# Moving the expert weight pieces between stages of GpSimd's program

### What is the reference?

```python
x = x + cross_attention0(layernorm(x), ctx, mask, fside)   # 16 heads, 256 keys per sequence
x = x + self_attention(layernorm(x))                       # 16 heads, head width 16 + 32 rotated
x = x + feed_forward(layernorm(x))                         # 8 experts, all of them for every token
x = x + cross_attention1(layernorm(x), ctx)
x = x + state_space(layernorm(x))                          # a scan over the 64 tokens
# the last step: grouped-query attention with rope ("la" in the kernel), then a mixture of experts
h = x + attention(rms_norm(x, norm1_w), Wq, Wk, Wv, Wo)
def moe(x, ...):
    topv, topi = jax.lax.top_k(x @ router_w + router_b, 2)
    comb = einsum(softmax(topv), one_hot(topi, 8))
    h1 = einsum('bsd,edf->ebsf', x, W1) + b1               # W1, W2: 8 x 256 x 1024
    h2 = einsum('bsd,edf->ebsf', x, W2) + b2
    eo = einsum('ebsf,efd->ebsd', h2 * silu(h1), W3) + b3  # W3: 8 x 1024 x 256
    return einsum('bse,ebsd->bsd', comb, eo)
return h + moe(rms_norm(h, norm2_w), ...)
```

### Which lines change?

GpSimd's 96 pieces are spread anew: 24 in sa (two a step), none in ffn, 34 in xa1, 22 in la (two in each of the first ten steps), four between la and the scatter of the rows, two right after the scatter, and ten in the experts' stage, two after each of the adds of blocks 0 to 4. SyncE's stores and loads are put in the same order. In the diff `PIECES` is 12, `EXPERTS` 8, `INNER_STEPS` 12, `SEQS` 16 and `BLOCKS` 23.

```diff
--- before.py
+++ after.py
@@ -393,11 +393,12 @@
         PREV = {"xa0": "ln", "sa": "xa0", "ffn": "sa", "xa1": "ffn", "ssm": "xa1", "rope": "ssm", "la": "rope"}
         ORDER = ["ln", "xa0", "sa", "ffn", "xa1", "ssm", "rope", "la", "moe"]
         RUN = ORDER
-        SA_PIECES = 3 * INNER_STEPS
-        XA1_PIECES = SA_PIECES + 6
+        XA1_PIECES = 2 * INNER_STEPS
         XA1_STEPS = SEQS + 1
         LA_PIECES = XA1_PIECES + 2 * XA1_STEPS
-        LA_EXTRA = EXPERTS * PIECES - LA_PIECES - INNER_STEPS
+        LA_EXTRA = 10
+        ROUTE_PIECES = LA_PIECES + INNER_STEPS + LA_EXTRA
+        BLOCK_PIECES = ROUTE_PIECES + 4
         w_parts, x_rows = t["w_parts"], t["x_rows"]
 
 
@@ -513,19 +514,23 @@
             load_expert(1)
             announce_expert(0)
             announce_expert(1)
-            for c in range(LA_PIECES, EXPERTS * PIECES):
+            for c in range(LA_PIECES, ROUTE_PIECES):
                 pass_piece(c)
 
             hold(sp, G["la"]["summed_up"], TILES)
             sp.dma_start(t["out"][0:TOKENS, :].rearrange("(i p) n -> p i n", p=P),
                          x[:, :].rearrange("p (i n) -> p i n", n=D)).then_inc(x_stored, 16)
             sp.dma_start(t["out"][TOKENS:TOKENS + P, :], x[:, 0:D]).then_inc(x_stored, 16)
+            for c in range(ROUTE_PIECES, BLOCK_PIECES):
+                pass_piece(c)
             hold(sp, G["la"]["xt"], TILES)
             load_expert(2)
             announce_expert(2)
             sp.wait_ge(scattered, 16 * 2 * TILES)
             for b in (FAST, 0, 1, FAST + 1, 2, FAST + 2, FAST + 3):
                 sp.dma_start(block_in[:, b, :], x_rows[b * BLOCK:(b + 1) * BLOCK, :]).then_inc(rows_in[b], 16)
+            for c in range(BLOCK_PIECES, EXPERTS * PIECES):
+                pass_piece(c)
             for s in range(2):
                 sp.wait_ge(piece_stored[s], 16 * EXPERTS * PIECES // 2)
             sp.wait_ge(routed, 2)
@@ -1628,7 +1633,7 @@
                         own = row_part(i).bitcast(F16)[:, 0:2 * D]
                         pool.tensor_tensor(own[:, D:], xn[:, :], own[:, 0:D], ALU.subtract).then_inc(g["row_lo"].sem, 1)
                     if st == "sa":
-                        pieces = range(3 * k, 3 * k + 3)
+                        pieces = range(2 * k, 2 * k + 2)
                     else:
                         first = LA_PIECES + k + min(k, LA_EXTRA)
                         pieces = range(first, first + 1 + (k < LA_EXTRA))
@@ -1684,15 +1689,10 @@
                 pool.sem_inc(tables, 1)
                 chain.restart()
 
-                for c in range(SA_PIECES, SA_PIECES + 2):
-                    split_piece(c % 2, c // 2)
                 for i in range(TILES):
                     hold(pool, G["ffn"]["rstd"], i)
                     inverse_root(G["ffn"], i, 1, mv_pair[:, 2 * (i % 4) + 1:2 * (i % 4) + 2], "stats", "rstd",
                                  rstd_pair[:, i % 4:i % 4 + 1])
-                    if i < 4:
-                        c = SA_PIECES + 2 + i
-                        split_piece(c % 2, c // 2)
                     if i in (4, 6):
                         cross("xa1", opening=(i - 4) // 2)
                     chain.restart()
@@ -1742,6 +1742,8 @@
             if "la" in RUN:
                 inner("la")
 
+            for c in range(ROUTE_PIECES, BLOCK_PIECES):
+                split_piece(c % 2, c // 2)
             hold(pool, G["la"]["row_lo"], TILES)
             pool.wait_ge(cleared, 16)
             pool.wait_ge(routed, 3)
@@ -1749,6 +1751,8 @@
                 for rank in range(2):
                     pool.indirect_dma_start(x_rows[:, :], bass.IndirectOffsetOnAxis(ap=slots[:, 2 * i + rank:2 * i + rank + 1], axis=0),
                                             row_part(i), None).then_inc(scattered, 16)
+            for c in range(BLOCK_PIECES, BLOCK_PIECES + 2):
+                split_piece(c % 2, c // 2)
             pool.wait_ge(x_stored, 32)
             for b in range(BLOCKS):
                 pool.wait_ge(out_taken, b + 1)
@@ -1756,6 +1760,8 @@
                     pool.wait_ge(added, 16 * b)
                 pool.indirect_dma_start(t["out"][:, :], bass.IndirectOffsetOnAxis(ap=row_of[:, b % 4:b % 4 + 1], axis=0),
                                         block_out[:, b % 2, :], None, compute_op=ALU.add).then_inc(added, 16)
+                for c in range(BLOCK_PIECES + 2 + 2 * b, min(BLOCK_PIECES + 4 + 2 * b, EXPERTS * PIECES)):
+                    split_piece(c % 2, c // 2)
 
 
         @block.vector
```

### Where does the old version spend its time?

The page is one execution under the profiler, slowest core; times in us unless marked ns, Lnnn a source line. Parts: engine busy times, 40 slices in busy tenths (PEclk is TensorE's granted clock), DMA queues, the critical chain, the costliest instruction groups (busy, mean ns, idle before and its releaser), DMA issues.

```text
span 915.2 us, 22512 instructions
## 1 busy us (share of the span) xinstructions
PE 796.8 (87%) x7813; PEld 589.1 (64%) x7813; DVE 533.9 (58%) x1448; ACT 428.7 (47%) x1495; POOL 469.0 (51%) x674
## 2 busy tenths in 40 slices
PE   5898998796987988899998868788689999999996
PEld 4776776685875434677776657666565565665664
DVE  3677787564874444688787477689453243332332
ACT  1777777244551442576667212588412333333322
POOL 5656664247666864887775158546735112112112
PEclk9999999997997999999999999999989999999999
DMA  6128321565555221555534420414273285155112
GB/s 215 44 73 268 98 76 44 203 197 173 155 168 165 69 92 58 186 174 161 168 111 155 171 108 1 138 58 131 92 243 112 69 261 169 29 163 173 19 13 24
DMA packets 65613, 115.01 MB, mean 126 GB/s; under 512 B 6368, under 2 KB 22496, under 8 KB 64992
## 3 DMA queue, kind: packets, MB, share of 16 engines
q1 hardware_dynamic: 59120, 106.29, 35.8%
q0 software_dynamic: 4080, 5.15, 3.4%
q10 hardware_dynamic: 2304, 2.13, 0.9%
HBM read 78.99 MB, written 34.55 MB: 124 GB/s over the span
## 4 chain that ended last, share of the span: by engine, by line
PE 59%; DVE 15%; ACT 7%; issue 6%; POOL 5%; DMA 5%; SPq 1%; POOLq 0%; DVEq 0%; another core or an unknown queue 0%; ACTq 0%
PE ps L992 5%; PE ps L673 5%; PE ps L1153 5%; PE ps L1155 4%; PE ps L1154 4%; ACT probs L1328 4%; PE ps L689 3%; PE ps L551 3%; DVE probs L1858 2%; DMA piece_in<-in_w 2%; PE ps L1177 2%; PE ps L713 2%; PE ps L1165 2%; PE ps L1179 2%; PE ps L1178 2%
## 5 line engine op out<-in xcount | busy, mean ns | idle before, releaser
L1757 POOL DMA_INDIRECT out_x<-vbuf,kbuf x23 | 35.9, 1560 | 176.0 <-ACT vbuf L1445 170.1
L1523 POOL TENSOR_TENSOR piece_out<-piece_in,piece_out 128x512 f16<-128x512 f32 x96 | 115.0, 1198 | 7.7
L2331 DVE TENSOR_TENSOR probs<-ps,ctx_t 128x512 f32<-128x512 f32 x46 | 29.6, 686 | 127.1 <-PE ps L1155 127.1
L1522 POOL CAST piece_out<-piece_in 128x512 f16<-128x512 f32 x96 | 62.1, 647 | 39.7 <-DMA piece_in<-in_w 38.9
L673 PE MATMUL ps<-pack_const,probs 128*128 128x128 f32 x512 | 74.3, 277 | 5.1 <-issue 3.6
L551 PE MATMUL ps<-ones 128*128 128x256 f16 x491 | 66.5, 295 | 10.0 <-DMA pack_const<-in_const 9.4
L1153 PE MATMUL ps<-arena,qbuf 128*128 x184 | 70.0, 380 | 1.3 <-ACT qbuf L1438 1.3
L673 PEld LDWEIGHTS ps<-pack_const,probs 128*128 128x128 f32 x512 | 56.8, 140 | 21.5 <-issue 15.6
L1154 PE MATMUL ps<-arena,qbuf 128*128 x184 | 69.7, 379 | 0.0
L1155 PE MATMUL ps<-arena,qbuf 128*128 x184 | 69.7, 379 | 0.0
L1269 ACT ACTIVATE probs<-probs,mx 128x256 f32<-128x256 f32 x128 | 63.1, 498 | 3.5 <-DVE mx L1858 3.5
(11 more groups left out here) (321 smaller groups left out, 2168.0 us busy)
## 6 DMA issues: line engine op xcount, KB each, us to landing
piece_in<-in_w SPq DMA_DIRECT2D x96, 256.0 KB, 2.9
w_parts<-piece_out SPq DMA_DIRECT2D x96, 256.0 KB, 2.0
arena<-w_parts SPq DMA_DIRECT2D x8, 3072.0 KB, 12.9
ctx_t<-in_ctx SPq DMA_DIRECT2D x32, 256.0 KB, 2.9
x_rows<-piece_out SPq DMA_DIRECT2D x1, 2990.0 KB, 12.5
qbuf<-x_rows ACTq DMA_DIRECT2D x16, 130.0 KB, 2.7
arena<-in_ffn SPq DMA_DIRECT2D x1, 2068.0 KB, 9.7
mask_i<-in_mask SPq DMA_DIRECT2D x32, 64.0 KB, 2.7
```

The costliest lines, as they stand in the source:

```text
L1523: pool.tensor_tensor(both[:, PIECE:], src, both[:, 0:PIECE], ALU.subtract).then_inc(piece_split, 1)
```

### How long did it take before?

| | |
|---|---|
| time, median of three runs | 917.38 us |
| the profiled execution | 917.04 us, span 915.2 us |
| PE busy | 796.8 us (87%) |
| POOL busy | 469.0 us (51%) |
| POOL L1522, cast of a piece, x96 | 62.1 us, 647 ns each, 39.7 us idle before them |
| POOL L1523, rest of a piece, x96 | 115.0 us, 1198 ns each |
| store of a piece (w_parts<-piece_out), issue to landing | 2.0 us |
| load of an expert (arena<-w_parts), 3,072 KB, issue to landing | 12.9 us |

### What happened to the run time?

The edit cost 1.7% of the run time.

The changed kernel takes 934.48 us (933.14 to 937.45), the kernel before 917.5 us: ratio 1.017, interval 1.0144 to 1.0197. That is 17 us slower. The two profiled executions have spans of 935.6 and 915.2 us, 20.4 us apart; the one of the changed kernel was the slowest of its four (937.45 us).

What follows compares the result with a forecast made beforehand. Two stages decide: self attention, with GpSimd on the path at both ends, and the experts' stage, with a new wait for expert 3's weights. Sum: 917.4 - 11 + 12.5 + 1 + 2, about 922 us, range 913 to 929.

Steps and rivals of the forecast that it cites:

- a late load of expert 3: Experts' stage: the load waits for all 96 pieces, is issued at about 754, and TensorE stands for 12 to 13 us.
- Block 4 starts at 726.64: Experts' stage: with 9.65 us a block from there, block 7, expert 3's first, wants its weights at about 756.
- The time of the load: Experts' stage: 14.65 us from one serial load to the next, so expert 3's weights come at about 769.
- The lower clock behind the gap: Experts' stage, after TensorE's wait for expert 3's weights: an estimated 1 to 3 us more.
- Self attention's gain: Two pieces a step cut DVE's waits: about 8 us at the first rstd, 2.5 to 3 at the end, together about 11.
- the feed-forward passes it on: Feed-forward, bound by TensorE: it hands on the about 11 us gained in self attention without adding to them.
- The last attention: The tenth step's second piece delays this stage's last tile by about 1 us.
- The pieces ahead of the scatter: Between last attention and experts' stage: the four pieces may hold the scatter for 0 to 2 us.

### Why was the prediction wrong?

The prediction said 922 us (913 to 929) and slower; it was 934.48 us, against 917.5 us of the kernel before. The direction and the main mechanism held. One block of the experts' stage was counted too few, and what four moved pieces do to routing and the first blocks was sized too small.

- **The main cause, a late load of expert 3: foreseen, mis-sized by about 8 us.** The last two of 96 weight pieces are split after block 4's add, and expert 3's load waits for all 96. It was issued at 752.34 us instead of 726.52; about 754 was forecast. TensorE stood for 20.1 us, and the step cost 22.8 us from one add to the next; 12.5 and about 2 were forecast. Loading expert 3 once the first 48 pieces (its own among them) were stored, all pieces left in place, brought the time down from 934.48 to 911.97 us. The reverse, one more wait ahead of that load in the kernel before, took 937.89 us.
- **The step that failed: "Block 4 starts at 726.64".** The prediction dated block 7, expert 3's first, by three blocks of 9.65 us from that row, at about 756 us. But the row is block 5's: the blocks' bias matmuls start at 680.29, 687.69, 696.57, 706.22, 716.93 and 726.58 us (726.64 in the chain of work that ended last). How the miscount arose is not on record. Two things invite it: blocks 0 and 1 lie 7.4 us apart and not 9.65, and block 4's add (746.50) comes about three block starts behind its first matmuls (716.93), next to block 7's. Block 7 wants its weights at about 746 us and not 756, 0.3 us ahead of block 4's add and not 9.1 us behind it.
- **The time of the load: forecast too long, which hid a part of that.** The prediction took the distance of two loads issued one after the other, 14.65 us. The weights landed 11.4 us after the issue, and TensorE started 11.6 us after it, 3.1 sooner. The load was issued 8.3 us behind block 4's add, 1.0 later than forecast. So the gap of 12.8 us that the forecast's terms give becomes 12.8 + 9.4 - 3.1 + 1.0 = 20.1 us, of which 9.4 are the miscounted block.
- **The lower clock behind the gap: right.** 1 to 3 us were estimated; the first dozen matmuls ran 0.43 us apart instead of 0.22, which cost 2.7 us.
- **Self attention's gain: right in kind, somewhat small.** About 11 us were forecast from two waits of DVE for a variance, 8.25 and 3.48 us. The stage's last normalisation came 11.6 us earlier from a start 1.3 us later, so about 13 us. In four kernels with two pieces a step, this one among them, the stage took 93.3 to 95.4 us from its first operation on DVE to that normalisation; in the two with three pieces it took 106.3 and 106.6. That is a gain of 11 to 13 us. That the feed-forward passes it on held for this change, which has no pieces there (13.2 us of lead at the last attention). It is no property of that stage: with self attention's pieces alone moved, so that 18 stood in the feed-forward, 12.5 of 15 us were lost before the second cross attention's first scores, and nothing was gained (ratio 1.0025).
- **The last attention: right.** The tenth step's second piece costs 1.1 us, about 1 was forecast.
- **The pieces ahead of the scatter: 0 to 2 us were forecast, about 6 came.** The prediction's sum adds 3 us for three terms, this one, the last attention's and the clock's, whose middles make 4. The pieces were thought to hold up the scatter on GpSimd. They did not: their last one ended at 670.7 us, 2.6 us before the first scatter at 673.36. They stretch DVE's small routing operations (0.23 to 1.06 us, 0.17 to 1.13), and routing takes 3.1 us longer. Behind that TensorE idles 4.78 us instead of 2.24 ahead of block 0, its granted clock is 0.50 in the next 5 us instead of 1.00, and the first add comes another 2.7 us later. Three kernels with these pieces, and three without, show both delays; the link to them is read from timelines, as no run moved the four alone.

In terms of rows: 13.2 us of lead at the start of the last attention, 4.9 lost in it (1.1 by the tenth step; the rest came with a lower clock, 0.68 in the stage's second 10 us, where another run with the same pieces had 1.00), 3.1 in routing, 2.7 in the first blocks, 22.8 at block 7. But for rounding that is 20.4 us behind, the difference of the two spans. The medians differ by 17 us.

### What carries over to other kernels?

Before background work is moved later, find who waits for its last item, and date that consumer by counting its own instructions from the first one on, not by a period or by a neighbour's marker. Here a wait for all 96 pieces, where 12 of them are needed, turned a late placement into a stall; waiting for the first 48 made the same placement 0.6% faster than the kernel before instead of 1.7% slower. And an idle GpSimd is not free room if DVE has a chain of short operations at that time.

### What did the runs show of the hardware?

- While POOL worked on a piece of 128 x 512, DVE operations of 0.17 to 0.23 us took up to 1.13 us and ended within 0.1 us of POOL's. Those stretched were tensor-tensor operations on two SBUF tensors, casts, tensor-scalar ones (0.60 us at 668.90) and a `SCALAR_TENSOR_TENSOR` (1.02 us at 669.75); a `TENSOR_REDUCE` in the same place kept 0.22 us. By the Trainium skill, "SBUF — State Buffer" (Who interferes with whom), the two engines share a port pair, and operations with two SBUF inputs and casts or tensor-scalar ones in some modes contend for it, while a reduce on this chip never does; the trace agrees in both.
- Idling ahead of a block cost more than itself: after 4.78 us of idle the granted clock was 0.50 for the first 5 us of block 0, and from block 0 to block 1 took 9.96 us instead of 7.40; after 2.24 us of idle it stayed at 1.00. The rows for this, of the stretches after and then before:

```profile
670.00:675.00 5.00, 0.50 (x5) 0.20 (x2) 4.41 (x20) 0.00 (x0) 2.07 (x3) 0.88 0.84 262
675.00:680.00 5.00, 4.72 (x14) 1.60 (x15) 0.00 (x0) 0.00 (x0) 3.78 (x5) 0.50 1.02 378
```

```profile
675.00:680.00 5.00, 3.05 (x40) 2.61 (x37) 4.50 (x26) 0.60 (x1) 1.22 (x1) 1.00 1.03 390
680.00:685.00 5.00, 4.71 (x25) 2.12 (x26) 0.00 (x0) 1.08 (x2) 3.89 (x4) 1.00 0.59 220
```
